# A routed two-layer vision tower: expert results written straight to token order by an indirect scatter, instead of stored by tile and gathered later

**Trace summary.** The page is one execution under the profiler, slowest core; times in us unless marked ns, Lnnn a source line. Parts: engine busy times, 40 slices in busy tenths (PEclk is TensorE's granted clock), DMA queues, the critical chain, the costliest instruction groups (busy, mean ns, idle before and its releaser), DMA issues.

```text
span 1016.9 us, 23502 instructions
## 1 busy us (share of the span) xinstructions
PE 729.0 (72%) x7296; PEld 541.2 (53%) x7297; DVE 566.4 (56%) x1989; ACT 374.2 (37%) x1010; POOL 459.3 (45%) x526
## 2 busy tenths in 40 slices
PE   5799988864107999906888888898888872699500
PEld 2355544433107999804556656666666662699500
DVE  0168788888623555534767874567767666122122
ACT  0111111111103555405656675576656420355300
POOL 0113377666654333167856511213355477322275
PEclk9899999885558999956979997899979765799855
DMA  9844557000018888541101000000000001677132
GB/s 362 312 190 190 201 212 273 19 17 22 28 53 232 248 242 237 160 141 33 34 24 29 23 2 2 1 3 3 3 13 13 12 24 43 197 207 196 47 83 75
DMA packets 56262, 106.87 MB, mean 105 GB/s; under 512 B 10854, under 2 KB 32726, under 8 KB 52846
## 3 DMA queue, kind: packets, MB, share of 16 engines
q1 hardware_dynamic: 41064, 81.80, 24.7%
q0 software_dynamic: 11264, 20.17, 7.3%
q10 hardware_dynamic: 3846, 3.75, 1.1%
HBM read 88.75 MB, written 16.91 MB: 104 GB/s over the span
## 4 chain that ended last, share of the span: by engine, by line
PE 50%; POOL 19%; issue 10%; DVE 9%; ACT 6%; DMA 4%; ACTq 1%; POOLq 1%; DVEq 0%; SPq 0%
PE ps L990 10%; POOL slots L801 9%; PE ps L998 8%; POOL arena L1074 6%; PE ps L449 4%; ACT arena L1387 3%; PE ps L1183 3%; PE ps L1218 3%; PE ps L1193 3%; PE ps L1237 3%; DMA regions<-in_regions 3%; PE ps L1246 2%; POOL rstd L318 2%; PE ps L1215 2%; PE ps L1250 2%
## 5 line engine op out<-in xcount | busy, mean ns | idle before, releaser
L449 PE MATMUL ps<-arena,wp 128*128 128x512 f32 (+1 forms) x304 | 144.3, 619 | 11.9 <-DMA wp<-in_wpr 11.9
L801 POOL DMA_INDIRECT slots<-xf_all,slot x120 | 128.7, 1073 | 38.4 <-issue 32.4
L313 POOL TENSOR_SCALAR spread<-mv 104x5 f32<-104x5 f32 x40 | 9.9, 247 | 271.9 <-DVE mv L300 271.6
L990 PE MATMUL ps<-arena 128*128 128x128 f32 x896 | 121.8, 280 | 0.2 <-issue 0.2
L961 POOL DMA_DIRECT2D arena<-slots x112 | 60.8, 543 | 127.2 <-PE ps L981 94.7
L990 PEld LDWEIGHTS ps<-arena 128*128 128x128 f32 x896 | 111.4, 196 | 1.0 <-issue 0.4
L449 PEld LDWEIGHTS ps<-arena,wp 128*128 128x128 f32 (+1 forms) x304 | 57.8, 200 | 74.7 <-issue 63.1
L998 PE MATMUL ps<-down_w,arena 128*128 x608 | 93.0, 286 | 1.8 <-DVE arena L1053 0.9
L1074 POOL DMA_INDIRECT arena<-results,slot_now x80 | 79.9, 999 | 28.5 <-issue 21.4
L998 PEld LDWEIGHTS ps<-down_w,arena 128*128 128x128 f32 x608 | 76.5, 191 | 8.3 <-issue 4.7
L1063 DVE TENSOR_TENSOR arena<-ps,bias 128x128 f32<-128x128 f32 x112 | 32.7, 292 | 82.4 <-PE ps L998 50.1
(11 more groups left out here) (202 smaller groups left out, 1497.0 us busy)
## 6 DMA issues: line engine op xcount, KB each, us to landing
arena<-in_xa SPq DMA_DIRECT2D x24, 1536.0 KB, 9.6
arena<-in_up SPq DMA_DIRECT2D x112, 258.0 KB, 3.4
arena<-slots POOLq DMA_DIRECT2D x112, 64.0 KB, 3.3
results<-arena SPq DMA_DIRECT2D x56, 128.0 KB, 3.3
stored_out<-h_tok SPq DMA_DIRECT2D x8, 260.0 KB
down_w<-in_down SPq DMA_DIRECT2D x1, 2048.0 KB, 8.6
slots<-xf_all,slot POOLq DMA_INDIRECT x120
arena<-results,slot_now POOLq DMA_INDIRECT x80
```

The source lines that it names most:

```text
L449: last = pe.matmul(ps[:, par, :], wp[0:rows_n, c, :], xs[0:rows_n, par, c, :], start=(c == 0), stop=(c == KF))
L801: pool.indirect_dma_start(out=d["slots"], out_offset=bass.IndirectOffsetOnAxis(ap=slot[:, k, t:t + 1], axis=0), in_=xf_all[:, t, :], in_of ...
L990: last = pe.matmul(ps[:, bank + r % 2, at * ET:(at + 1) * ET], up_w[:, r, f * D:(f + 1) * D], rowsT[:, r % 2, :], start=True, stop=True)
```

**Timings so far.**

| what | value |
|---|---|
| median of 3 runs | 1025.49 us (1013.32 to 1027.62) |
| the profiled execution | 1018.51 us, span 1016.9 us |
| TensorE busy | 729.0 us (72%) |
| VectorE busy | 566.4 us (56%) |
| ScalarE busy | 374.2 us (37%) |
| GpSimd busy | 459.3 us (45%) |
| mean granted TensorE clock | 0.833 |
| chain that ended last | PE 50%, POOL 19%, issue 10%, DVE 9%, ACT 6%, DMA 4% |
| phases in the span, us | tokens 0 to 306, experts 0 to 434, attention to 868, experts 1 to 956, gathers to the end |

**Task.**

```python
# layer 0: top 2 of 8 experts
logits = (jnp.einsum('btd,ed->bte', x, router_w) + router_b) / temp
topk_val, topk_idx = jax.lax.top_k(logits, TOP_K)
weights = jax.nn.softmax(topk_val, axis=-1)
...
a = jax.nn.silu(h1) * h2
y = jnp.einsum('bteh,edh->bted', a, fc2_w) + fc2_b
out = jnp.einsum('bted,bte->btd', y, cw)
...
# layer 1: top 1 of 8 experts
probs = jax.nn.softmax(t @ gate_W + gate_b, axis=-1)
idx = jnp.argmax(probs, axis=-1)
gw = jnp.max(probs, axis=-1)
hid = jax.nn.gelu(jnp.einsum('nd,edf->enf', t, W1) + b1[:, None, :])
out_all = jnp.einsum('enf,efd->end', hid, W2) + b2[:, None, :]
...
out = out * gw[:, None]
...
h = h + _L0_ffn_ref(_layernorm(h, axis=-1), ...)
h = h + _L1_attn_ref(_layernorm(h, axis=-1), ...)
h = h + _L1_ffn_ref(_layernorm(h, axis=-1), ...)
```

**Modification.** Each row in `slots` gets two more columns: the token's weight for this expert and its place in the output. So a tile's results are weighted inside the expert phase and scattered by GpSimd straight to token order; in layer 1 the row also brings `h_tok`, the sum is made in the tile, and it is scattered into the output tensor. The rows of a tile are loaded by SyncE, and their buffer comes free when the tile's scatter has landed. The weights are made group by group in the phases before. The gathers, the closing weighting and the stores go, and attention reads layer 0's results with plain loads. Rows of a tile that belong to no token go to spare rows behind the others.

```diff
-PACK = 2
-RING = 4 * PACK
+RING = 8
+LAG = 3
...
+ROW = 2 * D + 2
+R_W, R_ID = 2 * D, 2 * D + 1
...
         def p1_scalar(act):
...
+                if has(i, 4, G + 4):
+                    g = i - 4
+                    act.wait_ge(q["gap_ready"], g + 1)
+                    act.activation(rowbuf[:, bass.ts(g, T), R_W], gap[:, :], ACT.Sigmoid)
+                    act.activation(second[:, g % 2, :, D], gap[:, :], ACT.Sigmoid, scale=-1.0).then_inc(q["weight_ready"], 1)
...
-                    last = act.activation(xf_all[:, bass.ts(g, T), :], xf[:, :, :], ACT.Copy)
+                    act.activation(xf_all[:, bass.ts(g, T), :], xf[:, :, :], ACT.Copy)
+                    after(act, s_second[g % 2], 16 * T * (g // 2))
+                    last = act.activation(second[:, g % 2, :, 0:D], xf[:, :, :], ACT.Copy)
                     last.then_inc(q["xfT_kept"], 1)
...
         def p1_gpsimd(pool):
...
-                    pool.wait_ge(q["xfT_kept"], i - 3)
-                    scatter(pool, 0, i - 4, 0)
+                    g = i - 4
+                    pool.wait_ge(q["xfT_kept"], g + 1)
+                    pool.wait_ge(q["weight_ready"], g + 1)
+                    scatter(pool, 0, g, 0)
+                    after(pool, s_second[g % 2], 16 * T * (g // 2))
+                    pool.tensor_copy(second[:, g % 2, :, D + 1], row_ids[:, 1, bass.ts(g, T)])\
+                        .then_inc(q["second_ids"], 1)
...
                 if has(i, 4, G + 4):
+                    pool.wait_ge(q["second_ids"], i - 3)
                     scatter(pool, 0, i - 4, 1)
...
         def experts_sync(sp, layer):
...
-            def store(t, r):
-                sp.wait_ge(q["out_ready"], t + (base + PACK))
-                sp.dma_start(results[bass.ds(t * ET, PACK * ET), :].rearrange("(n p) d -> p n d", p=ET),
-                             rows_out[:, r:r + PACK, :]).then_inc(pack_out[r // PACK], 16)
+            def fetch_rows(t, r):
+                row = sp.value_load(tile_row[0:1, bass.ds(t, 1)], min_val=0, max_val=E * CAP - ET)
+                if not isinstance(t, int) or t + base >= RING:
+                    sp.wait_ge(tile_out[r], ring_count(t, r, base - RING, 16))
+                sp.dma_start(rows_in[:, r, ROW - width:ROW], d[f"slots{layer}"][bass.ds(row, ET), :]).then_inc(rows_at[r], 16)
 
             def emit(t, r):
                 if within(t + RING, layer):
                     fetch(t + RING, r)
-
-                if r % PACK == 1 and within(t - (PACK + 1), layer):
-                    store(t - (PACK + 1), (r - (PACK + 1)) % RING)
-
+                if within(t + RING - LAG, layer):
+                    fetch_rows(t + RING - LAG, (r - LAG) % RING)
...
         def experts_gpsimd(pool, layer):
...
-            with pool.Fori(1, NE[layer] // RING) as k:
-                for r in range(RING):
-                    fetch(RING * k + r, r)
+            for t in range(NE[layer]):
+                r = t % RING
+                pool.wait_ge(ex["out_ready"], t + base + 1)
+                pool.indirect_dma_start(out=d["out"] if layer else d["results0"],
+                                        out_offset=bass.IndirectOffsetOnAxis(
+                                            ap=row_of[:, r:r + 1], axis=0),
+                                        in_=rows_out[:, r, :], in_offset=None).then_inc(tile_out[r], 16)
...
         def experts_vector(dve, layer):
...
-                        dve.wait_ge(pack_out[r // PACK], ring_count(t, r, base - RING, 16))
+                        dve.wait_ge(tile_out[r], ring_count(t, r, base - RING, 16))
+                    dve.tensor_tensor(row_of[:, r:r + 1], rows_in[:, r, R_ID:R_ID + 1], dump[:, layer, r:r + 1], ALU.min)
                     dve.tensor_tensor(rows_out[:, r, :], ps[:, 4 + r % 2, 0:D],
-                                      bias2[:, bass.ds(expert_of(dve, t), 1), :].squeeze(1), ALU.add).then_inc(q["out_ready"], 1)
+                                      bias2[:, bass.ds(expert_of(dve, t), 1), :].squeeze(1), ALU.add).then_inc(q["sum_ready"], 1)
+                    dve.wait_ge(q["sum_ready"], t + (base + 1))
+                    weight = rows_in[:, r, R_W:R_W + 1]
+                    if layer == 0:
+                        ins = dve.tensor_scalar(rows_out[:, r, :], rows_out[:, r, :], weight, None, ALU.mult)
+                    else:
+                        ins = dve.scalar_tensor_tensor(out=rows_out[:, r, :], in0=rows_out[:, r, :], scalar=weight,
+                                                       in1=rows_in[:, r, 0:D], op0=ALU.mult, op1=ALU.add)
+                    ins.then_inc(q["out_ready"], 1)
...
         def attention_vector(dve):
...
-                for t in range(T):
-                    ht = h_tok[:, g * T + t, :]
-                    last = dve.scalar_tensor_tensor(out=ht, in0=got[:, g % 2, k, t, :],
-                                                    scalar=weight[:, k, g * T + t:g * T + t + 1], in1=ht,
-                                                    op0=ALU.mult, op1=ALU.add)
-                last.then_inc(q["combined"], 1)
+                ht = h_tok[:, bass.ts(g, T), :]
+                dve.tensor_tensor(ht, ht, got[:, g % 2, k, :, :], ALU.add).then_inc(q["combined"], 1)
...
+        def attention_sync(sp):
+            for g in range(G):
+                after(sp, at_["combined"], 2 * g - 2)
+                for k in range(2):
+                    first = (k * G + g) * GT
+                    sp.dma_start(got[:, g % 2, k, :, :], d["results0"][first:first + GT, :].rearrange("(t p) d -> p t d", p=TP))\
+                        .then_inc(got_in[g % 2], 16)
...
-                if has(i + 3, 0, G):
-                    fetch_results(i + 3, 0)
...
             experts_vector(dve, 1)
-            last_vector(dve)
...
             experts_gpsimd(pool, 1)
-            last_gpsimd(pool)
```

More of the change, by code:

```diff
@@ L90, in build_program @@
         ps = ctx.enter_context(nc.psum_tensor("ps", [128, 8, 512], F32))
-        h_tok = sb("h_tok", [TP, NT, D])
-        xf_all = sb("xf_all", [TP, NT, D])
+        rowbuf = sb("rowbuf", [TP, NT, ROW])
+        h_tok, xf_all = rowbuf[:, :, 0:D], rowbuf[:, :, D:2 * D]
+        second = sb("second", [TP, 2, T, D + 2])
+        row_ids = sb("row_ids", [TP, 2, NT])
+        dump = sb("dump", [ET, 2, RING])
+        row_of = sb("row_of", [ET, RING], I32)
+        gap = sb("gap", [TP, T])
         mats = sb("mats", [D, NMAT, D])
@@ L109, in build_program @@
         tile_expert = sb("tile_expert", [1, max(NE)], I32)
-        weight = sb("weight", [TP, 2, NT])
         slot = sb("slot", [TP, 2, NT], I32)
-        result_slot = sb("result_slot", [TP, 2, NT], I32)
         tile_row = sb("tile_row", [1, max(NE)], I32)
@@ L124, in build_program @@
         next_row = sb("next_row", [TP, E])
-        slot_now = sb("slot_now", [TP, 2, 2, T], I32)
-        zeros = sb("zeros", [ET, D])
+        tails = sb("tails", [ET, 2, ROW])
         maskf = sb("maskf", [D, 4 * S])
@@ L171, in build_program @@
         cls_rden, at = carve(at, D, (2,))
+        peak, at = carve(at, D, (2, 2, 4))
+        rden, at = carve(at, D, (4, 2))
+        o_tok, at = carve(at, D, (2, D))
+        gaps, at = carve(at, TP, (T, E))
+        odds, at = carve(at, TP, (T, E))
+        total, at = carve(at, TP, (T,))
         got, at = carve(at, TP, (2, 2, T, D))
@@ L178, in build_program @@
         up_w, at = carve(at, 128, (RING, 4 * D + 4))
-        rows_in, at = carve(at, ET, (RING, D))
+        rows_in, at = carve(at, ET, (RING, ROW))
         rowsT, at = carve(at, D, (2, ET))
@@ L245, in build_program @@
         s_regions = sem("regions_empty_again")
-        s_zero = sem("zeros_ready")
+        s_second = [sem(f"second_rows_scattered{k}") for k in range(2)]
         s_tails = sem("tails_written")
@@ L268, in build_program @@
         load(regions[:, :], d["regions"])
+        load(row_ids[:, :, :], d["row_ids"])
+        load(tails[:, :, :], d["tails"])
+        load(dump[:, :, :], d["dump"])
         x_in = [[sem(f"x_in{p}{k}") for k in range(len(PARTS))] for p in range(2)]
@@ L273, in build_program @@
                  "bz_ready scanned state_ready out_mm xb_ready hb_ready out_read y_ready scaled_ready h_ready "
-                 "xf_ready xf_turned xfT_ready xfT_kept logit_mm logit_ready shrink_step").split()
+                 "xf_ready xf_turned xfT_ready xfT_kept logit_mm logit_ready shrink_step gap_ready weight_ready ids_ready "
+                 "second_ids").split()
         p1 = {n: sem("p1_" + n) for n in names}
@@ L331, in build_program, with steps @@
         rs = [{n: sem(f"route{k}_{n}") for n in ("step", "chose", "ranked", "settled")} for k in range(2)]
-        s_gap = sem("logit_gaps_ready")
-        s_exp = sem("exponentials_ready")
         s_tiles = sem("expert_tiles_ready")
[L339 to L347, removed]
+        def steps(eng, emit, last):
+            for i in range(last):
                 emit(i, i % 2)
@@ L352, in has @@
```

(152 more changed lines are left out.)

14 lines of the change are left out of this document (3 added, 11 removed).

**Effect.** New time over old: 1.0145, so slower.

| what | before | after |
|---|---|---|
| median | 1024.89 us (1013.32 to 1027.62, 4 runs) | 1032.67 us (1026.49 to 1035.77, 4 runs) |
| ratio, 95% interval | | 1.0145 [1.0083, 1.0208] |
| profiled execution, its span | 1018.51 us, 1016.9 us | 1035.77 us, 1034.0 us |
| TensorE, VectorE busy | 729.0, 566.4 us | 758.1, 583.8 us |
| ScalarE, GpSimd busy | 374.2, 459.3 us | 381.5, 383.4 us |

A forecast was written before the change was run, and what follows sets the result against it. SyncE's queue, not TensorE, was to limit the expert phases. Terms: -53 - 19 + 6 + 57 + 18 = +9 us on 1025.5, then a lean to a small gain: 1015 us, range 973 to 1055.

The forecast's parts named there:

- The tail: After layer 1's expert phase: gathers, VectorE work and stores, 58 us, give way to some 5 us; gain about 53 us.
- The start of attention: Before attention: two plain loads replace ten gathers; gain 13 to 14 us at the start, an estimated 5 us after it.
- The token phase: In eight groups, GpSimd's id copy and handshake delay the next indirect issue by up to 1.2 us; taken as 6 us.
- The expert phases: SyncE's added row loads make a tile cost 2.3 to 2.4 us, adding 57 us in layer 0, 18 in layer 1.
- the last one: Closing step of the forecast: from a sum of +9 us it leaned to a small gain, 1015 us against 1025.5.
- row loads might issue faster than weight loads: On SyncE in the expert phases: first reason for leaning from +9 us to 1015 us; no separate size given.
- the ring run ahead in part: In the expert phases: loads partly run ahead of the tiles; second reason for leaning to 1015 us, no separate size.
- The slow side named: TensorE, idle a third of each tile, is granted less clock; tiles reach 2.8 us, the time ends near 1070 us.
- The fast side named: In the expert phases, a row load cheap on SyncE keeps tiles below 1.8 us; the time ends near 975 us.

**Why the prediction was wrong.**

The main cause of the measured slowdown, from 1024.89 to 1032.67 us: SyncE took over the row loads and became the limit of both expert phases. A load with an offset from a register holds its queue for about 1.2 us, for 65 KB of rows as for 258 KB of weights, and with two such loads for each tile the tile went from 1.66 to 2.48 us in layer 0 and from 1.97 to 2.50 us in layer 1. The two phases grew by 57.5 and 20.3 us. That outweighs what the change was good for: 56.2 us at the end and 12.3 us in attention. With the row loads moved to SyncE and nothing else, the old kernel took 1124.01 us, where it had taken 1022.03; with half of them moved from SyncE to ScalarE's queue the new kernel took 988.71.

Point by point:

- The tail. Forecast: the 40 gathers, the weighting and the stores go, for some 5 us, a gain of 53 us. Right: 4.8 us are left of 61.0.
- The start of attention. Forecast: 13 to 14 us saved up to the first normalised tile, and 5 us after it. The first was right (24.0 to 10.3 us, -13.7). The second didn't show: from that tile to layer 1's first load it took 412.4 us against 410.9. But the same attention code took 420.5 us there in a run whose only change was a second register load for each row load of the expert phases, so a gain of 5 us can't be told from the spread, and whether the later gathers had been hidden entirely stays open.
- The token phase. Forecast +6 us, measured +2.6, which is less than the 7.6 us by which the same code differs between that run and this one.
- The expert phases. Forecast: SyncE's queue becomes the limit, 2.3 to 2.4 us for a tile instead of 1.55, +57 and +18 us. Right in mechanism, and the sizes came out at +57.5 and +20.3 us, with some luck: both tile times were about 0.1 us too low. The spacing of two weight loads was taken as 1.57 less 0.41 us, but 0.41 us is the issue of a result store; a weight load's issue shows as 0.33, which gives 1.24 us, and two of these make the 2.48 us measured. And 1.55 us for a tile before left out the loop's start; eight tiles give 1.66. The two errors nearly cancel in the difference.
- Missing: the handover from experts to attention. The barrier opened 7.2 us after the last result, where it had taken 2.0, because GpSimd, now busy up to the last tile, enters it with a drain of 7.14 us that used to be over long before. That is +5.2 us, and no term of the sum had it.
- The step that failed: the last one. The terms summed to +9 us, which on 1025.5 is 1034.5 us, 0.2% from the 1032.67 measured. The prediction then left its sum and leant to a gain, 1015 us, because row loads might issue faster than weight loads and the ring run ahead in part. Neither holds. A row load of 65 KB and a weight load of 258 KB held SyncE for the same 1.2 us. And a ring of 8 tiles can run ahead only once, in a phase of 72, so it doesn't help against a queue that is short of time at every tile. The trace of before spoke against the first reason already: GpSimd's own row loads, with the same register load, followed each other every 1.15 us at the phase's start, no faster than SyncE's weight loads.

```profile
306.98 0.61 POOL L961 DMA_DIRECT2D arena<-slots  x1 [8.40 <-issue]
308.15 0.57 POOL L961 DMA_DIRECT2D arena<-slots  x1 [0.56 <-issue]
309.29 0.54 POOL L961 DMA_DIRECT2D arena<-slots  x1 [0.56 <-issue]
310.45 0.54 POOL L961 DMA_DIRECT2D arena<-slots  x1 [0.61 <-issue]
```

- That the sum comes so near the medians is partly luck too. Stretch by stretch the two profiled executions differ by +17.1 us, 8 more than the sum: the handover (5.2), less gain in attention (6.7) and more in the expert phases (2.8), against a better tail (3.2) and token phase (3.4).
- The slow side named, TensorE losing clock in its idle third: not in the steady tiles. The granted clock from 340 to 490 us was 1.00, its upper level of 2.4 GHz, with TensorE busy about three quarters of the time. It happened once at the start of each expert phase. There SyncE issues five weight loads in a row (4.70 us) and no row load; in layer 0 TensorE then stood idle for 4.59 us, up to 333.56, waiting for rows; in this wait its granted clock fell, and from 332 to 338 us it was 0.50, its lower level of 1.2 GHz.
- The fast side named, a cheap row load on SyncE: ruled out by the spacing of 1.2 us in the queue, and by the two runs named above, one with the row loads put on SyncE (1124.01 us) and one with half of them taken off it (988.71 us).

The Trainium skill, page "DMA: Bandwidth & Descriptors", section "Issuing engines are not separate DMA queues", says that issuing from several engines at once only saves the sequencer's time to initiate a DMA, "which is usually small relative to the DMA itself". The first half agrees with this case: moving half of the row loads to ScalarE's queue moved no less data, and took a tile of layer 0 from 2.48 to 1.88 us. The second half is right for the issue alone, 0.33 us against 2.3 us from issue to landing of a 65 KB row load, but it is no measure of whether a queue is full. With its register load each load held the queue for 1.2 us, and while the transfers of several tiles run side by side, these 1.2 us add up: easing them took the kernel from 1032.67 to 988.71 us (on two chips).

**What to carry to other kernels.**

Before a load moves to another queue, add up what that queue issues for each tile, register loads included, and compare it with the tile's time; a queue that looks idle in the busy table can be full. Count a tile's time over whole passes of the loop. When the terms of a sum come from rows, forecast the sum: a discount for which no row speaks took a right analysis to the wrong side. Ending work in an indirect scatter from GpSimd removes a gather pass, but when GpSimd then works up to the last tile, count its drain ahead of the next barrier.

**What was new about the hardware.**

- A load with an offset from a register held SyncE's queue for 1.09 us in the unrolled code at a phase's start, and mostly for 1.16 to 1.28 us in the loop, with no wait in between. Of this the load of the register shows as 0.27 us, the issue as 0.33. A second register load added 0.53 us for each tile. The size moved (65, 129 or 258 KB) didn't matter.
- ScalarE's queue took a load every second tile between its own operations, and SyncE's time for a tile fell from 2.48 to 1.88 us.
- GpSimd's drain at a barrier took 7.14 us behind its last indirect scatter, though that scatter had landed 4.7 us before the drain ended. In the kernel before it took 6.12 us, and was hidden because GpSimd had finished early.
- TensorE kept its full clock at three quarters busy from 340 to 490 us, and was at half of it from 332 to 338 us, after the clock had fallen in a wait of 4.59 us.
